# Patch embedding, attention and mixture of experts in one kernel: order of early loads, GpSimd pieces, and output projections beside the last attention group

**Profile.** One profiled execution on the slowest core, in us unless ns is written; L12 is line 12 of the kernel. 1 busy time (PEld: TensorE's weight loads), 2 busy tenths in 40 slices (PEclk: granted clock), 3 DMA queues, 4 the chain that ended last, 5 costly groups with the idle time before them and its releaser, 6 DMA issues.

```text
span 316.3 us, 7140 instructions
## 1 busy us (share of the span) xinstructions
PE 280.8 (89%) x2462; PEld 215.7 (68%) x2462; DVE 196.0 (62%) x439; ACT 138.9 (44%) x274; POOL 103.0 (33%) x165
## 2 busy tenths in 40 slices
PE   3879969999978997799998997999999999999950
PEld 2658857778756886699965675677676676766740
DVE  0287768988967768968888878444434344443330
ACT  0114279898843660046666656333232232232210
POOL 3791000000002730062411565354453543623131
PEclk9999999999979997979999999999999999999995
DMA  6991003315105720099999999989888898987631
GB/s 196 404 380 37 2 3 97 98 50 175 67 2 159 272 93 13 0 310 294 351 331 228 175 242 251 158 141 133 127 132 140 128 147 104 154 126 114 93 35 17
DMA packets 69185, 47.28 MB, mean 149 GB/s; under 512 B 50816, under 2 KB 61824, under 8 KB 69024
## 3 DMA queue, kind: packets, MB, share of 16 engines
q1 hardware_dynamic: 62672, 35.79, 46.6%
q0 software_dynamic: 5760, 9.18, 17.0%
q10 hardware_dynamic: 720, 1.84, 1.7%
HBM read 28.98 MB, written 5.90 MB: 110 GB/s over the span
## 4 chain that ended last, share of the span: by engine, by line
PE 74%; DVE 12%; ACT 5%; DMA 4%; issue 3%; POOLq 1%; SPq 0%; ACTq 0%; DVEq 0%
PE bank L893 15%; PE bank L895 14%; PE bank L894 14%; PE bank L907 6%; PE bank L1037 5%; PE bank L1085 3%; PE bank L968 3%; PE bank L953 2%; DMA experts<-in_patches 2%; PE bank L977 2%; PE bank L1013 2%; PE bank L1137 2%; PE bank L1136 2%; DMA fw<-xh 1%; ACT experts L498 1%
## 5 line engine op out<-in xcount | busy, mean ns | idle before, releaser
L893 PE MATMUL bank<-experts,fw 128*128 x200 | 62.6, 313 | 3.5 <-DVE experts L262 2.2
L451 POOL DMA_INDIRECT out<-fw,row_of x25 | 40.8, 1631 | 74.4 <-DVE fw L854 52.6
L895 PE MATMUL bank<-experts,fw 128*128 (+1 forms) x201 | 62.8, 312 | 0.0
L894 PE MATMUL bank<-experts,fw 128*128 x200 | 62.5, 313 | 0.0
L846 DVE SCALAR_TENSOR_TENSOR fw<-bank,fw 128x352 f32<-128x352 f32 x50 | 26.1, 524 | 50.1 <-ACT fw L557 50.0
L557 ACT ACTIVATE fw<-bank 128x352 f32<-128x352 f32 x50 | 23.2, 464 | 70.0 <-PE bank L895 69.9
L424 POOL DMA_INDIRECT xh<-x2d,row_of x25 | 28.9, 1157 | 38.6 <-DVE row_of L796 21.2
L893 PE MATMUL bank<-experts,xa 128*128 x126 | 34.4, 273 | 1.7 <-DVE xa L877 1.7
L894 PE MATMUL bank<-experts,xa 128*128 x126 | 34.3, 273 | 0.0
L895 PE MATMUL bank<-experts,xa 128*128 x125 | 34.1, 273 | 0.0
L907 PE MATMUL bank<-experts 128*128 128x256 f32 x108 | 28.2, 415 | 5.6 <-DMA experts<-in_patches 5.6
(11 more groups left out here) (181 smaller groups left out, 525.5 us busy)
## 6 DMA issues: line engine op xcount, KB each, us to landing
experts<-in_L_ffn_w SPq DMA_DIRECT2D x14, 352.0 KB, 5.6
stage<-in_L_ffn_w SPq DMA_DIRECT2D x9, 352.0 KB, 3.7
experts<-in_patches SPq DMA_DIRECT2D x7, 384.0 KB, 8.8
shared_w<-in_L_ffn_w SPq DMA_DIRECT2D x6, 352.0 KB, 4.9
stage<-in_L_ffn_w SPq DMA_DIRECT2D x5, 384.0 KB, 5.1
shared_w<-in_L_ffn_sw SPq DMA_DIRECT2D x3, 384.0 KB, 5.0
experts<-in_L_ffn_w SPq DMA_DIRECT2D x3, 384.0 KB, 6.8
x2d<-experts POOLq DMA_DIRECT2D x9, 128.0 KB, 3.5
```

The lines of the kernel that those rows point to most:

```text
L451: pool.indirect_dma_start(acc, bass.IndirectOffsetOnAxis(row_of[:, b - 2:b - 1], 0), ysb[:, b % 2, :], None, compute_op=ALU.add).then_inc( ...
L893: t.matmul(psum, stat(0), lo, start=first, stop=False)
L894: t.matmul(psum, stat(0), hi, start=False, stop=False)
L895: return t.matmul(psum, stat(1), hi, start=False, stop=last)
```

**Old kernel.**

| | before |
|---|---|
| median of 3 runs | 318.35 us (317.29 to 319.6) |
| profiled execution | 318.0 us, span 316.3 us |
| TensorE busy | 280.8 us (89%) |
| VectorE busy | 196.0 us (62%) |
| ScalarE busy | 138.9 us (44%) |
| GpSimd busy | 103.0 us (33%) |
| mean granted TensorE clock | 0.972 |

**Task.**

```python
h = einsum('bnd,ed->bne', patches, W_proj) + b_proj + pos_emb
x = layernorm(h); q, k, v = heads(x)            # 16 heads of 16
s = einsum('bhqd,bhkd->bhqk', q * 16**-0.5, k)
a = where(causal, 1 + s + 0.5*s*s, 0)
h = h + merge(einsum(a, v) / (a.sum(-1) + 1e-6)) @ Wo.T
x = layernorm(h)
w, i = top_k(softmax(x @ gate_w.T), 2)
h = h + sum_e comb[:, e] * swiglu(x, w1[e], w2[e], w3[e]) + swiglu(x, sw1, sw2, sw3)
```

**Patch.** The bias row is loaded behind both halves of patch tile 0. GpSimd adds the bias row in single tiles, and fills `probs` by 16 memsets of two heads in place of one. ScalarE runs one square root on a constant before the first that is needed. Output projections 0 and 1 are issued inside the last attention group (g = 10), 2 and 3 directly behind the loop; what remains of groups 8, 9 and 10 (normalise, turn, copy) moves into the tile loop on TensorE and VectorE, and the ScalarE copy of group 10 moves behind the first tile.

```diff
 # SyncE
                     sp.dma_start(px[:, T, 0:HP], x[T, :, 0:HP]).then_inc(s(f"px_in{T}"), 16)
+                    sp.dma_start(px[:, T, HP:PD], x[T, :, HP:PD]).then_inc(s(f"pxh_in{T}"), 16)
                     if T == 0:
                         sp.dma_start(bias_b, b_proj.unsqueeze(0).to_broadcast([P, D])).then_inc(s("bias_in"), 16)
-                    sp.dma_start(px[:, T, HP:PD], x[T, :, HP:PD]).then_inc(s(f"pxh_in{T}"), 16)
 # GpSimd
-                nc.gpsimd.tensor_tensor(hres[:, lo:hi, :], hres[:, lo:hi, :],
-                                        bias_b.unsqueeze(1).to_broadcast([P, hi - lo, D]), ALU.add).then_inc(s("pb_add"), 1)
+                for T in range(lo, hi):
+                    nc.gpsimd.tensor_tensor(hres[:, T, :], hres[:, T, :], bias_b, ALU.add).then_inc(s("pb_add"), 1)
...
-            nc.gpsimd.memset(probs[96:P, :, :, :], 1.0).then_inc(s("probs_z"), 1)
-            pool.wait_ge(s("probs_z"), 1)
+            for a in range(2):
+                for h in range(0, HEADS, 2):
+                    nc.gpsimd.memset(probs[96:P, a, h:h + 2, :], 1.0).then_inc(s("probs_z"), 1)
+            pool.wait_ge(s("probs_z"), HEADS)
 # ScalarE
             act.wait_ge(s("consts"), 1)
+            nc.scalar.activation(std[:, TILES - 1:TILES], one[:, :], ACT.Sqrt)
             std_dev(0, "", 1.0, eps[:, :])
...
             std_dev(0, "2", XS ** -2, eps_x[:, :])
-            o_evict(GROUPS - 1)
             for T in range(TILES + 1):
...
+                if T == 0:
+                    o_evict(GROUPS - 1)
 # VectorE: patch_res waits for pb_add of its own tile
+                dve.wait_ge(s("pb_add"), T + 1)
 # VectorE, group loop
+                if g == GROUPS - 1:
+                    oT_ev(g - 3, GT)
...
                 masked(g, g % 2, 0)
-                if g >= 3:
+                if 3 <= g < GROUPS - 1:
                     oT_ev(g - 3, GT)
                 for r in range(1, 4):
                     masked(g, g % 2, r)
-                if g >= 2:
+                if 2 <= g < GROUPS - 1:
                     o_norm(g - 2, g % 2)
...
             ln_moments(0, "2")
-            oT_ev(GROUPS - 3, GT)
-            o_norm(GROUPS - 2, 1)
+            o_norm(GROUPS - 3, 0)
 # VectorE, tile loop
                 if T == 0:
+                    oT_ev(GROUPS - 3, GT)
+                elif T == 1:
+                    o_norm(GROUPS - 2, 1)
+                elif T == 2:
                     oT_ev(GROUPS - 2, GT)
+                elif T == 3:
                     o_norm(GROUPS - 1, 0)
-                elif T == 1:
+                elif T == 4:
                     oT_ev(GROUPS - 1, TOK - GT * (GROUPS - 1))
 # TensorE, group loop
                     turn_o(g - 3, (g - 3) % 2)
+                if g == GROUPS - 1:
+                    oproj(0)
+                    pe.wait_ge(s("v_ev"), GROUPS)
+                    oproj(1)
...
 # TensorE, behind the group loop
-            oproj(0)
+            for T in range(2, 4):
+                pe.wait_ge(s("sq"), 4 * (GROUPS - 1) + T - 1)
+                oproj(T)
             turn_o(GROUPS - 3, 0)
-            pe.wait_ge(s("v_ev"), GROUPS)
-            oproj(1)
+            values(GROUPS - 1, 0)
+            x2t(0)
             by_query(GROUPS - 2)
-            values(GROUPS - 1, 0)
-            oproj(2)
-            turn_o(GROUPS - 2, 1)
-            x2t(0)
-            by_query(GROUPS - 1)
-            oproj(3)
-            turn_o(GROUPS - 1, 0)
             for T in range(1, TILES):
...
                 if T + 3 < TILES:
                     oproj(T + 3)
+                if T == 1:
+                    turn_o(GROUPS - 2, 1)
+                    pe.wait_ge(s("o_raw"), GROUPS)
+                elif T == 2:
+                    by_query(GROUPS - 1)
+                elif T == 3:
+                    turn_o(GROUPS - 1, 0)
                 logits(T - 1)
```

More of the change, by code:

```diff
@@ L391, in _ @@
             pos_bias(1)
-            pool.wait_ge(s("pb_add"), 2)
+            pool.wait_ge(s("pb_add"), 3)
             for e in range(E):
@@ L408, in _ @@
             pos_bias(3)
-            pool.wait_ge(s("pb_add"), 4)
-            nc.gpsimd.memset(probs[96:P, :, :, :], 1.0).then_inc(s("probs_z"), 1)
-            pool.wait_ge(s("probs_z"), 1)
+            pool.wait_ge(s("pb_add"), TILES)
+            for a in range(2):
+                for h in range(0, HEADS, 2):
+                    nc.gpsimd.memset(probs[96:P, a, h:h + 2, :], 1.0).then_inc(s("probs_z"), 1)
+            pool.wait_ge(s("probs_z"), HEADS)
             pool.wait_ge(s("ramp_s"), 1)
@@ L509, in _ @@
             x_hi(TILES - 1)
-            act.wait_ge(s("probs_z"), 1)
+            act.wait_ge(s("probs_z"), HEADS)
             for g in range(GROUPS):
@@ L616, in patch_res @@
             def patch_res(T):
-                for i, (lo, _, _) in enumerate(POS):
-                    if lo == T:
-                        dve.wait_ge(s("pb_add"), i + 1)
+                dve.wait_ge(s("pb_add"), T + 1)
                 ln_res(T, "h_res", "h_mm", bank[4 + T % 2][:, 0:D], 1.0)
@@ L985, in turn_o, with oproj @@
                 ins.then_inc(s("oT_mm"), 1)
+            def oproj(T):
+                pe.wait_ge(s("oT_s"), min(GROUPS, ((T + 1) * P - 1) // GT + 1))
+                if T >= 4:
+                    pe.wait_ge(s("op_res"), T - 3)
+                for k in range(DC):
+                    ins = t.matmul(bank[OP[T % 4]][:, 0:D], oT[:, k, tokens(T)], w_in[:, 3, k * D:(k + 1) * D],
+                                   start=k == 0, stop=k == DC - 1)
+                ins.then_inc(s("op_mm"), 1)
             pe.wait_ge(s("x_lo"), 1)
@@ L1006, in _ @@
             pe.wait_ge(s("gate_in"), 16)
[L1008 to L1015, removed]
             def x2t(T):
```

**Effect.** New time over old: 0.9691, so faster.

| | before | after |
|---|---|---|
| median | 318.98 us (317.29 to 319.76, 4 runs) | 309.98 us (306.67 to 311.9, 4 runs) |
| ratio | | 0.9691, 95% interval 0.963 to 0.9751 |
| profiled execution | 318.0 us, span 316.3 | 309.61 us, span 307.8 |
| TensorE / VectorE busy | 280.8 / 196.0 us | 277.7 / 193.3 us |
| GpSimd busy | 103.0 us | 104.8 us |

What follows compares the result with a forecast made beforehand. TensorE was taken to bound the kernel nearly everywhere, with 74% of the span. Patch stage 3.2 us plus end of attention 2.5 minus 0.4 behind gave 5.3 us gained: 313.0 us, range 310.0 to 316.5.

Steps and rivals of the forecast that it cites:

- The load order of the first patch tile: Patch stage: TensorE's 0.97 us wait for the second half of tile 0 shrinks, as its transfer is issued earlier; 0.5 us gained.
- The table load: Patch stage: removing ScalarE's 1.28 us table load before the first transpose returns 0.7 us, as the transpose waited only 0.72.
- GpSimd in pieces: Patch stage: a memset in sixteenths holds VectorE only briefly, 1.8 us gained, plus 0.2 for wide adds cut to single tiles.
- The end of attention: End of attention: early projections 0 and 1 let the first residual add follow the last mask, 2.1 us earlier; 2.5 counted.
- the tile loop: Behind attention: group work spread over this loop gives some back; the rival put about 0.5 us on each of five tiles.
- What comes behind: Routing chain, shared expert and expert blocks: weight loads may not move fully with the earlier start, so 0.4 us is lost.
- The rival by which all of the gain is given back: Tile-loop latency and GpSimd pieces still holding VectorE return all gain: 319 us; chances 0.17 within 1%, 0.03 slower.

**Why the prediction was right in direction and too small.**

The kernel got faster, as forecast, but by 9.0 us (318.98 to 309.98, ratio 0.963 to 0.9751) instead of 5.3. The main cause of the outcome is that TensorE, which bounds the kernel, no longer stands idle in two places, early in the patch stage and at the end of attention, and that the change also removed the slow stretches beside these pauses and gained in the tile loop behind attention: the first attention projection comes 4.8 us earlier, and the stretch from there to the router's first reduction is 5.1 us shorter. With the end-of-attention reordering alone the kernel took 314.49 us against 320.34 for the kernel before in the same rounds (ratio 0.9815), and the router point came 5.2 us earlier; the patch-stage part makes up the rest. The waits were found rightly. What failed are two terms of the sum, 2.1 and 2.6 us too small: the first load order, and the end of attention.

**The load order of the first patch tile: 0.5 us was counted, 2.6 measured.** The forecast saw a wait of 0.97 us for the second half of the tile and counted half of it as returned. With the bias row alone put back before that half, the first attention projection came 2.59 us later (35.51 against 32.92) and the kernel took 312.76 us (ratio 0.9772 against 0.9691). Two more traces with the same patch stage as the changed kernel had that projection at 32.74 and 33.30, so the size is 2.2 to 2.8. The failing step is that the forecast priced the wait and not the pace beside it. Weight loads took 337 ns to the end of the tile before (190 later on), and its 12 matmuls were done at 11.65 us; without the pause they took 337 ns only to 7.8 us, and the 12 were done at 9.0. The granted clock reads 1.00 in that stretch in both traces and would have told nothing; the durations did. The Trainium skill ("TensorE: Matmul & The Clock Gate", Part 1) says that the array starts throttled and that activity releases it; the 337 and 190 ns loads agree with it. It also warns that recorded clock events can be unreliable, and the 1.00 beside 337 ns loads fits that warning.

**The table load: 0.7 counted, 0.95 measured** (311.35 us with the early square root left out). TensorE's wait for its turn (0.72) was nearer than the load's own 1.28 us; it came out higher because tile 0 was now earlier and TensorE's wait grew to 1.08. The Trainium skill ("ScalarE: Activation LUTs", What ACT_TABLE_LOAD costs) puts the load at about 1283 ns and the switch of tables with a drain at about 2.66 us. The trace agrees on the load, 1.28 us, but the square root began 0.01 us behind it (14.13 us), so here the switch costs 1.28.

**GpSimd in pieces: 2.0 counted, 1.63 with everything whole again**, of which 0.65 were already there before the first long hold, as tile 0 was later in that launch; about 1.0 belongs to the holds. The mechanism is as forecast: a VectorE tensor_scalar of 0.41 us took 2.75 beside a 2.97 us fill before and 0.50 beside the pieces, but only 1.17 and 1.52 when it met whole instructions late. The Trainium skill ("SBUF — State Buffer", section "SBUF: two separate sides") calls the port pair that GpSimd and, in some of its modes, VectorE use an exclusive lock for the whole instruction; the trace agrees, since the 2.75 us tensor_scalar ended 0.15 us behind the fill (22.66 against 22.51), and beside 16 pieces it was held for under 0.2 us.

The terms with only one part undone add to 5.2 us (2.59 + 0.95 + 1.63), or to 4.5 with the 1.0 for the holds; 4.8 were measured together. The traces do not settle more than that.

**The end of attention: 2.5 counted, 5.1 measured.** The two idle times, 1.91 us of TensorE and 2.14 of VectorE, were seen as one gain of 2.1, and the tile loop was expected to give some back. The gain itself was about right: with VectorE's copy of group 7 and both projections put back to their old places, the wait of 1.91 us returned and the stage from the first attention projection to the router was 1.75 us longer. With the projections alone put back it was 0.40 longer: what removed most of the wait is VectorE's copy standing first in the last group, not the early projections, to which the forecast gave the credit. The failing step is what stood beside this gain. First, a term left out: behind the wait, the clock of the trace before fell to 0.50 for about 3 us, and TensorE's turn of group 8 to VectorE's first residual add took 4.18 us there against 2.68 in the two traces that have the same order and clock 1.00, so 1.5 us. Second, a term with the wrong sign: the tile loop, feared as the place that gives the gain back, gained about 1.9 us (from the first residual add to the router 20.65 us before, 18.74 with copy and projections back but the new tile loop kept). The tile loop was not run alone. The fall of the clock did not come in the launch with the same wait put back, so how often it costs its 1.5 us is open. The Trainium skill ("TensorE: Matmul & The Clock Gate", HAM oscillation) says that pauses of TensorE can throttle it again; the trace before agrees, with 1.00 before the wait and 0.50 behind it.

**What comes behind: 0.4 counted as lost, 1.4 measured**, a net of larger parts that vary. Up to the shared expert the lead stayed 9.87 us. There it grew by 1.7, as the clock was at 0.50 in the kernel before (first down projection 2.47 us against 1.56, next up projection 3.43 against 2.68). Then it shrank: TensorE waited 2.84 us for the turned block of tokens instead of 1.26, and its clock fell to 0.50 behind this wait. From the router's first reduction to the end, the traces took 201.6 us before, 203.0 changed, and 202.7 to 205.7 in the six others, with the same code from there on, so the 1.4 is one draw of a stretch that varies by 3 us. The rival by which all of the gain is given back did not come.

**What to carry to other kernels.**

Price a pause of TensorE with the slow matmuls that stand beside it: read the durations of its weight loads on both sides, not the idle time alone, and at the start of a kernel do not rely on the clock row. Before adding work to fill a wait, look at what the awaited engine does first: one 0.4 us copy moved ahead of a conversion and a mask cut a 1.9 us wait to 0.6. Cut long GpSimd instructions that run beside VectorE work into pieces; what one whole instruction costs depends on the moment of meeting (2.75, 1.52 and 1.17 us here for a 0.41 us instruction), so judge it by its length: beside the 2.97 us fill the longest hold added 2.3.

**What the runs showed of the hardware.**

- At the start, the granted clock of 1.00 does not fit the pace. Weight loads of 128x128 f32 took 337 ns until beyond 10.9 us before and 190 ns later, and 277 to 337 ns at 91.8 to 93.8 us where the clock read 0.50.
- The slow start ends at different times. With the same load order and no pause, the first fast weight load started at 7.6 to 10.1 us in five traces, and the 12 matmuls of tile 0 ended at 9.00 us in one launch and at about 10.4 in another (the one with GpSimd's work in whole instructions).
- The same wait of 1.91 us was followed by clock 0.50 in one launch and by 1.00 in another.
- TensorE's wait for the turned block of tokens differed too. First expert matmul behind that block, before:

```profile
167.42 0.32 PE L893 MATMUL bank<-experts,fw 128*128 x1 [1.26 <-DMA fw<-xh]
```

After, with the clock behind it:

```profile
157.46 0.32 PE L901 MATMUL bank<-experts,fw 128*128 x1 [2.84 <-DMA fw<-xh]
```

```profile
158.00:160.00 2.00, 2.00 (x9) 1.01 (x8) 0.30 (x1) 0.00 (x0) 1.17 (x1) 0.50 0.94 308
```
